# First layer's experts: the next group's W1 products stand 3, 3, 2, 0 behind the four tiles of a group

## Time and profile before

| | before |
|---|---|
| median time | 628.69 us |
| profiled execution, its time | 625.03 us |
| its span | 623.1 us |
| mean granted TensorE clock | 0.837 |
| PE busy | 511.5 us (82%) |
| DVE busy | 335.5 us (54%) |
| ACT busy | 287.0 us (46%) |
| chain that ended last | PE 66%, DVE 17%, ACT 9% |

### The profile page before, as it was taken

How to read it: one execution, slowest core, us unless ns; L and a number is a source line. 1 busy time by engine, 2 the same in 40 slices (tenths; PEclk the granted TensorE clock), 3 DMA queues, 4 the chain that set the end, 5 groups by cost and what they waited for, 6 DMA issues and landing times.

```text
span 623.1 us, 10440 instructions
## 1 busy us (share of the span) xinstructions
PE 511.5 (82%) x2995; PEld 392.4 (63%) x2995; DVE 335.5 (54%) x1128; ACT 287.0 (46%) x913; POOL 187.7 (30%) x192
## 2 busy tenths in 40 slices
PE   5789762796989888558999939799899999999940
PEld 4444321375658656544477817467799999999940
DVE  2752938566325889993034792800355555555516
ACT  4465574433365676613100286133255566655620
POOL 6500004100000000010000000377767777777750
PEclk9999985699696988865555579799799999999975
DMA  6450000000000000580000001022212222111127
GB/s 204 130 175 1 0 1 1 0 1 0 2 0 1 1 1 0 227 362 20 0 1 1 2 21 56 19 61 60 58 47 56 57 58 56 56 54 54 52 84 297
DMA packets 11714, 35.45 MB, mean 57 GB/s; under 512 B 4721, under 2 KB 5451, under 8 KB 11147
## 3 DMA queue, kind: packets, MB, share of 16 engines
q1 hardware_dynamic: 5451, 20.23, 8.7%
q0 software_dynamic: 6208, 14.55, 8.4%
HBM read 27.36 MB, written 7.41 MB: 56 GB/s over the span
## 4 chain that ended last, share of the span: by engine, by line
PE 66%; DVE 17%; ACT 9%; DMA 3%; issue 3%; POOL 2%; SPq 0%; DVEq 0%; POOLq 0%
PE pst L1201 47%; PE pst L1502 5%; PE pst L1345 3%; PE pst L1208 2%; PE pst L1409 2%; PE pst L1411 2%; ACT sb_sq L602 2%; DMA sb_late<-ys 2%; ACT sb_lpad L670 1%; DVE sb_x_row L737 1%; ACT sb_work L592 1%; PE pst L1519 1%; DVE sb_bn L723 1%; DVE sb_early L962 1%; DVE sb_h L983 1%
## 5 line engine op out<-in xcount | busy, mean ns | idle before, releaser
L700 ACT ACTIVATE sb_sq<-pst,sb_b1T 128x128 f32<-128x128 f32 x316 | 90.2, 368 | 67.9 <-PE pst L1201 67.9
L459 POOL DMA_INDIRECT sb_area<-rows,sb_row_list x56 | 54.3, 969 | 139.5 <-DVE sb_row_list L1138 122.8
L1201 PE MATMUL pst<-sb_xT,sb_zc 128*128 128x128 f32 x632 | 85.5, 279 | 1.9 <-DVE sb_xT L1172 1.9
L1201 PE MATMUL pst<-sb_work,sb_sq 128*128 x632 | 83.8, 276 | 0.5 <-DVE sb_x_row L1176 0.5
L1201 PE MATMUL pst<-sb_xT,sb_w_e 128*128 128x512 f32 x128 | 68.9, 669 | 13.6 <-ACT sb_late L660 10.6
L1201 PEld LDWEIGHTS pst<-sb_xT,sb_zc 128*128 128x128 f32 x632 | 78.4, 195 | 2.3 <-issue 2.3
L1201 PEld LDWEIGHTS pst<-sb_work,sb_sq 128*128 128x128 f32 x632 | 77.2, 193 | 0.7 <-issue 0.7
L468 POOL DMA_INDIRECT ys<-sb_area,sb_dest_list x56 | 54.6, 976 | 19.9 <-issue 10.8
L1170 DVE COPY sb_zc<-sb_early 128x512 f32 x79 | 35.4, 448 | 35.2 <-issue 29.8
L447 POOL TENSOR_TENSOR sb_h<-sb_h,sb_row 128x512 f32<-128x512 f32 x4 | 5.1, 1269 | 158.7 <-DVE sb_x_row L737 158.7
L1201 PEld LDWEIGHTS pst<-sb_xT,sb_w_e 128*128 128x128 f32 x128 | 24.3, 213 | 43.2 <-ACT sb_late L660 21.4
(11 more groups left out here) (262 smaller groups left out, 899.7 us busy)
## 6 DMA issues: line engine op xcount, KB each, us to landing
sb_work<-in_ffn_w SPq DMA_DIRECT2D x1, 4096.0 KB, 13.6
sb_early<-in_ffn_w SPq DMA_DIRECT2D x1, 4096.0 KB, 12.3
sb_late<-ys SPq DMA_DIRECT2D x4, 512.0 KB, 6.7
sb_row<-in_rows SPq DMA_DIRECT2D x1, 1216.0 KB, 7.3
rows<-sb_x_row SPq DMA_DIRECT2D x1, 1152.0 KB, 4.2
sb_w_e<-in_moe_w SPq DMA_DIRECT2D x2, 512.0 KB
sb_w_e<-in_ffn_w SPq DMA_DIRECT2D x2, 512.0 KB, 3.9
sb_xT<-ys SPq DMA_DIRECT2D x2, 512.0 KB, 8.4
```

The source lines that it names most:

```text
L459: pool.indirect_dma_start(out=xin(n), out_offset=None, in_=rows_dram[0:T, :], in_offset=bass.IndirectOffsetOnAxis(ap=row_list[:, n:n + 1], ...
L700: ins = nc.scalar.activation(hT[:, n % 2, f, :], bank[4 + n % 2][:, f * P:(f + 1) * P], ACT.Gelu, bias=b1T[:, bass.ds(e * FC + f, 1)])
L1201: return nc.tensor.matmul(out_, lhsT, rhs, start=start, stop=stop)
```

```diff
+        next_experts = ((0, 1, 2), (3, 4, 5), (6, 7), ())
...
                 squares(i)
                 if g + 1 < NG:
-                    hidden0(g + 1, 2 * j)
-                    hidden0(g + 1, 2 * j + 1)
+                    for e in next_experts[j]:
+                        hidden0(g + 1, e)
                 if i > GT and j == 1:
                     root(V_D, g - 1)
...
                     outputs0(g * GT + j)
-                    if g + 1 < NG:
-                        hidden0(g + 1, 2 * j)
-                        hidden0(g + 1, 2 * j + 1)
                     if g * GT + j == 1:
                         combine_transposed("combT0", E0, comb0_ready)
                         weighted_rows(tr, "beta0", "combT0", E0, w_beta)
+                    if g + 1 < NG:
+                        for e in next_experts[j]:
+                            hidden0(g + 1, e)
```

## The result

The changed kernel took 639.82 us (median; 636.97 to 649.41) where the kernel before took 628.46 us (627.33 to 629.56). The ratio is 1.0163, 95% interval 1.0137 to 1.0189, so about 10.2 us more. Two of its six executions (649.06 and 649.41 us) were in a slower state and don't count in the ratio. That is slower, as forecast, but above the forecast's range and nearly twice its size.

A forecast was written before the change was run, and what follows sets the result against it. The prediction took VectorE to set the pace where the change acts, ScalarE and TensorE close behind. Its terms, 3.5 + 3.5 - 0.5, gave about 6.5 us lost, shaded to 5.5: 634.2 us, range 630.3 to 637.8.

The forecast's parts named there:

- The third product stalls VectorE: Opening pairs of tiles: third product waits for the first Relu to empty its bank; stall 3 us where 1.8 to 2 stood.
- Net loss of 1.5 to 2 us in each of the two later groups: Groups two and three: longer stalls in the opening pair, 0.5 to 1 us more in the second pair, net 1.5 to 2.
- The boundary's waits go: At a group's start the first z's wait of 1.11 us goes; worth 1 to 2 us at three boundaries, less at last.
- 3 to 4 us lost in the first group: First group: third product delays tile 1 and combT's transposes by 1.3 us; beta's and three more products precede tile 2.
- 0.5 us won at the last boundary: Last group boundary: the freed wait wins about 0.5 us, less than at the other boundaries.
- The shading: Whole kernel: the summed loss of about 6.5 us was lowered to 5.5 us for the forecast.

## Why the prediction had the direction and the cause right and the size wrong

The main cause: only two PSUM banks hold W1's products. The third product behind a tile of groups 1 and 2 must wait for the first Relu behind the same tile's squares, the next tile's outputs stand behind that product on TensorE, and VectorE runs dry. With 3, 3, 2, 0 on both engines and a third bank for those groups' products the kernel took 628.63 us against 627.59 before (ratio 1.0027, 0.9996 to 1.0058), where the change had 1.0163; the four pairs of tiles in the two groups fell from 50.1 to 38.6 us. Before the change they took 40.6. With beta's products ahead in both kernels, 3, 3, 2, 0 in the two later groups cost about 9.4 us (ratio to before 1.0115 with it, 0.9965 without). A slow clock isn't needed for the loss: with 3, 3, 2, 0 in those groups alone tiles 4 and 5 took 13.43 us at a granted clock of 1.00, where they took 10.84 at 1.00 before.

- **The third product stalls VectorE: this mechanism was right, and its size is the step that failed.** The forecast put squares, Relu, product and half a tile in series, some 4 us, and so a wait of 3 us in each opening pair, where 1.8 to 2 us of waits stood. At full clock it is that: 4.33 us from the end of one z to the start of the next and a wait of 3.27, in the kernel with 3, 3, 2, 0 in the two later groups alone. But in the changed kernel's profile the series is 5.90 and 6.37 us and the two waits are 4.85 and 5.31. The sum priced the product at 0.9 us and a half tile at 1.1, their times at full clock, while the product took 2.08 and 2.07 us and the half tile behind it 1.8 and 2.1, because the clock had just fallen to 0.56 and 0.51 (below). These rows of the changed kernel's timeline show a first half tile still slow and the second at full clock:

```profile
217.75 0.63 PE L1342 MATMUL pst<-sb_area,sb_ones 65*128 65x512 bf16 x1
...
218.18 1.52 PE L1346 MATMUL pst<-sb_w_e,sb_work 128*128 128x128 f32 x8
219.54 0.38 PE L1342 MATMUL pst<-sb_area,sb_ones 65*128 65x512 bf16 x1
219.76 1.05 PE L1346 MATMUL pst<-sb_w_e,sb_work 128*128 128x128 f32 x8
```

- **Net loss of 1.5 to 2 us in each of the two later groups.** Wrong: 4.2 and 5.2 us (19.7 became 23.9, 20.9 became 26.2). The opening pairs lost 2.95 and 3.92 us; the pairs behind them 1.3 each, where 0.5 to 1 was forecast, with new waits of 0.39 and 0.69 us in the one and 0.46 and 0.69 in the other. The two groups together lost 9.5 us where 3.5 were forecast: 6.9 instead of about 2.2 in the opening pairs, of which the slow clock makes about 3.6 (below) and a further wait of 0.66 us, ahead of the fourth z of tiles 8 and 9, a part of the rest; and 2.6 instead of about 1.5 in the pairs behind them.
- **The boundary's waits go.** Right at the first boundary: 1.11 us before the first z of the second group became none. At the start of the third group that z had not waited before either, so the 1 to 2 us at each of three boundaries were too general. Where nothing new stands in the way this is worth about 2 us: with 3, 3, 2, 0 in the first group alone the pair of tiles 4 and 5 took 8.86 us instead of 10.84.
- **3 to 4 us lost in the first group.** The changed kernel's trace has 2.7 (27.39 became 30.09), but that it came so near is luck: it is the difference of two larger terms. With beta's products moved alone the stretch fell to 24.17 us, which the forecast had not considered, and the third products then cost 5.9 us (24.17 to 30.09), with the wait ahead of tile 1 grown from 2.14 to 5.60 us. The granted clock over the stretch was 0.81 before, 0.93 with beta moved alone and 0.89 after, so how much of either term is the order isn't settled. In the whole kernel the first group doesn't count: with it alone changed, beta's products ahead, the time was 627.41 us against 628.63, ratio 0.9994 (0.9964 to 1.0025). In that profile its tiles lost 4.3 us (31.71 against 27.39) and the freed boundary gave 2.0 back (8.86 against 10.84). Tiles 8 and 9 gave another 1.7 (10.41 against 12.07), but they did so with beta's products moved alone too (10.42), so that is no gain of a boundary: the clock was 1.00 in both and 0.86 before.
- **0.5 us won at the last boundary.** The number came true, 19.32 became 18.70 us, but the order isn't all of it. With the products two by two as before, the tiles of the fourth group took 19.32 and 19.21 us where the clock was 0.84 in their first pair, but 18.71 where it was 1.00 (beta's products moved alone). The changed kernel took 18.70 at 0.66 and no z waited. By these profiles the new order takes away a wait of about half a microsecond that is there only when the clock is low.
- **The shading.** The terms summed to 6.5 us and were shaded to 5.5; nothing in the rows asked for that, and it went away from the measured 10.2.

The clock is an amplifier, and not the cause: over the stage it is 0.88 before and 0.87 after. What changed is where its slow stretches fall. This view of the changed kernel has the two waits and the stretches right behind them (start and end, duration, busy time of PE, PEld, DVE, ACT and POOL, granted clock, DMA share, GB/s):

```profile
211.60:215.80 4.20, 0.49 (x2) 0.00 (x0) 3.29 (x11) 3.04 (x19) 0.00 (x0) 0.99 0.00 0
215.80:219.60 3.80, 3.71 (x12) 2.40 (x13) 0.00 (x0) 1.30 (x3) 0.00 (x0) 0.56 0.00 0
236.00:240.70 4.70, 0.00 (x0) 0.00 (x0) 3.78 (x12) 3.03 (x19) 0.00 (x0) 0.89 0.00 0
240.70:246.60 5.90, 5.80 (x20) 4.34 (x21) 1.21 (x3) 2.07 (x9) 0.00 (x0) 0.51 0.00 0
```

TensorE is idle and its clock is granted at 0.99 and 0.89 (2.4 GHz for most of it); then the product is released, VectorE has nothing left to do, and the clock is 0.56 and 0.51, near the lower level of 1.2 GHz. The Trainium skill, "TensorE: Matmul & The Clock Gate", Part 1: The HAM clock gate, says that "the default state is throttled, and activity releases the throttle". These four rows agree: the half clock follows idle stretches of 3.79 and 5.97 us. With an idle stretch of 1.46 us ahead of it the same product took 1.13 us. With four filler products put into the first of the two waits the clock stayed at 1.00, the product took 1.13 us and VectorE waited 3.27. How much of the 10.2 us the clock makes isn't settled; a wait of 4.85 against 3.27 us, and 5.31 against that, puts it near 3.6 us for the two waits, an estimate.

## What to carry to other kernels

Before giving an engine more work in a row than its output has buffers, follow the buffer: the piece that exceeds them waits for the consumer, and everything behind it in that engine's order waits too. Two banks carried pairs of products and let TensorE run a tile ahead; a third product per tile needed a third bank, and with it the same order cost nothing that could be told from noise (ratio 1.0027, 0.9996 to 1.0058), though it won nothing either. Price what is released at the end of such a wait at both clocks: here the same product took 1.13 us or 2.08.

## What was not expected of the hardware

- The same wait, behind the same order of work, was 3.27 us in one profile and 4.85 in another. The product behind it took 1.13 us where TensorE had idled 1.46 us, and 2.08 where it had idled 3.79. The length of the idle stretch alone doesn't foretell it: the third product behind tile 0 took 1.13 us after 2.34 us of idle TensorE in the changed kernel, and 1.94 after 2.33 us in the kernel with the first group alone changed, which has the same code up to there.
- Nor is TensorE's share of busy time a sign of its clock: before the change it was busy 39.29 us of 40.00 (300 to 340 us) at a granted clock of 0.50, and in the 100 us from 480 to 580 us it was busy throughout at 1.00.
- Filling part of TensorE's waits with eight more products in all shortened the stage from 98.9 to 96.2 us and yet made the kernel slower (ratio to before 1.0289, against 1.0163 without them).
- Moving beta's products ahead of two other products, with no other change, gave 0.9965 (0.9937 to 0.9992). In the profile their 32 matmul rows took 4.05 us at a granted clock of 1.00, where they had taken 5.94 at 0.62; whether the order or the luck of the clock brought that isn't settled:

```profile
191.75 4.05 PE L1202 MATMUL pst<-sb_w_beta,sb_combT 8*128 8x128 f32 x32 [0.67 <-ACT sb_combT L621]
```
